# Pair products of an embedding tower: four of them moved into the row gather, and turned twins copied four at a time

## The chip, the cores and the metric

The kernel runs on all 8 NeuronCores of one Trainium2 chip, each core on its own 256 of 2048 batch rows, with no exchange between cores. The metric is the device time of one execution in microseconds, that of the slowest core.

## The reference, cut to what matters

Each batch row picks 32 rows of 64 numbers, one from each of 32 tables. For every one of the 496 pairs of fields (i < j), the row of field i goes through a 64x64 matrix of that pair and is multiplied into the row of field j. The 496 results and 16 dense numbers go through three dense layers.

```python
e = jnp.stack([tbl_0[ids[:, 0]], tbl_1[ids[:, 1]], ..., tbl_31[ids[:, 31]]], axis=1)   # 2048 x 32 x 64
left = jnp.einsum('bpd,pde->bpe', e[:, idx_i, :], W)                                    # W: 496 x 64 x 64
z = jnp.sum(left * e[:, idx_j, :], axis=-1)
h = jnp.concatenate([z, dense_ctx], axis=1)
h = jnp.maximum(h @ W_top1 + b_top1, 0.0)
h = jnp.maximum(h @ W_top2 + b_top2, 0.0)
y = h @ W_top3
```

Everything is float32.

## The kernel before, in words

A core's 256 rows are two tiles of 128 (t = 0, 1). Two neighbouring fields make a twin (m = 0 to 15), 128 columns wide. The program has two stages that follow each other, and a short tail.

**The gather.** GpSimd (POOL) issues 64 indirect DMAs (L262), two for each twin, in the order `ARRIVALS`: tile 0 from twin 15 down to 0, then tile 1. TensorE turns each twin that has landed into PSUM (`x_ps`, L384), and ScalarE copies it to `x` in SBUF (L281), one twin at a time; TensorE turns the next only when the copy of the one before is done. SyncE loads the weights meanwhile (L237 and on), in 15 pieces of two cells.

**The steps.** The 496 pairs are cut into cells, and these into 62 steps of one list, `STEPS`, that all engines walk in the same order. 30 steps are *flat* (15 cells, each once for a tile) and 32 are *tall* (16 cells, two halves each, both tiles at once). They alternate, flat then tall, up to the last few.

- A flat step: TensorE forms `left` = x times W, batch rows on partitions (L409; L402 for the cell "own"). VectorE multiplies by the gathered rows into a buffer of `flat` (L343). Of its 16 pairs ScalarE sums 9, one instruction each (L288, `ACT_PAIRS`); of the other 7, GpSimd adds halves and then quarters (L271, L274), and VectorE reduces what is left (L358), three steps later.
- A tall step: TensorE forms `left` with the pair's columns on partitions (L422), VectorE multiplies by `x` into `tall` (L351), and TensorE sums two such steps at a time with a matrix of zeros and ones (L435).

`left` has three slots in PSUM, so TensorE runs up to two steps ahead of VectorE: before step k it waits for the product of step k - 2. The first three steps are tighter (`CAREFUL`): each waits for the product of the step before it. When 8 flat cells are summed, TensorE turns their 128 columns of `z` (`turn_z`, L449) and ScalarE copies them (L297); that happens at the steps in `Z_FLAT_AT`, and for tall sums at those in `SUMS_AT` (L301).

**The tail.** The three dense layers (L454, L496, L500 and L502), with ScalarE and VectorE between them.

Before the change TensorE turns all 32 twins before it gives step 0, so no step starts until the last row of the gather has landed, though a flat step of tile 0 needs only some twins of tile 0.

Of the kernel before, what the change touches and what calls it, by code (L numbers as in the profile page):

```python
# [59 lines left out]

N_TALL = 16
# [8 lines left out]


def step_list():
    flat = [("flat", c, t) for c in range(len(FLAT_CELLS)) for t in range(TB)]
# [9 lines left out]
def flat_before(k):  # L88
    return sum(s[0] == "flat" for s in STEPS[:k])
# [13 lines left out]
NFLATS, NTALLS = 4, 6  # L103

ACT_PAIRS = 9

TURN = 2

CAREFUL = 3
H1_SLOT = (NSTEP - 4) % NLEFT  # L110
# [9 lines left out]


ARRIVALS = [(t, m) for t in range(TB) for m in range(NM - 1, -1, -1)]

# [11 lines left out]
SUMS_AT = {AT["tall", NTALL // TALL_CHUNKS * (c + 1) - 1] + NLEFT: c for c in range(TALL_CHUNKS - 1)}  # L135
Z_FLAT_AT = {AT["flat", CHUNK_CELLS * (c + 1) - 1, TB - 1] + 4: c for c in range(FLAT_CHUNKS - 1)}


def build():
# [14 lines left out]
    with ExitStack() as ctx:  # L154
# [95 lines left out]
        def _(pool):  # L250
# [9 lines left out]
            for i, (t, m) in enumerate(ARRIVALS):  # L260
                for f in (2 * m, 2 * m + 1):
# [3 lines left out]
                    ).then_inc(rows_loaded[i], 16)  # L265
            for k in range(NSTEP):
                if STEPS[k][0] == "flat":
                    n = flat_before(k)
                    pool.wait_ge(prod_ready, k + 1)
                    pairs = flat_products(k).rearrange("p (r d) -> p r d", d=D)[:, ACT_PAIRS:, :]  # L270
                    nc.gpsimd.tensor_tensor(pairs[:, :, 0:D // 2], pairs[:, :, 0:D // 2], pairs[:, :, D // 2:D],  # L271
                                            ALU.add).then_inc(halved, 1)
                    pool.wait_ge(halved, n + 1)
                    nc.gpsimd.tensor_tensor(pairs[:, :, 0:D // 4], pairs[:, :, 0:D // 4], pairs[:, :, D // 4:D // 2],  # L274
                                            ALU.add).then_inc(quartered, 1)

        @block.scalar
        def _(act):
            for i, (t, m) in enumerate(ARRIVALS):
                act.wait_ge(x_in_psum, i + 1)  # L280
                nc.scalar.activation(x[:, m, t, :], x_ps[:, i % K1, :], ACT.Copy).then_inc(x_ready, 1)  # L281

# [7 lines left out]

            for k in range(NSTEP):
# [24 lines left out]
        def _(dve):  # L316
            def multiply_flat(k):
# [3 lines left out]
                if n >= NFLATS:  # L321
                    dve.wait_ge(summed_by_act, n - NFLATS + 1)
                    dve.wait_ge(summed_by_dve, n - NFLATS + 1)
# [30 lines left out]
            def end_sums(k):  # L354
                t, c, at = z_place(k)
                dve.wait_ge(quartered, flat_before(k) + 1)
                pairs = flat_products(k).rearrange("p (r d) -> p r d", d=D)[:, ACT_PAIRS:, 0:D // 4]
                nc.vector.tensor_reduce(z[:, t, c, at + ACT_PAIRS:at + 16], pairs, AXIS.X, ALU.add).then_inc(summed_by_dve, 1)  # L358

            for k in range(NSTEP):  # L360
# [15 lines left out]
        def _(pe):  # L376
            pe.wait_ge(ident_ready, 1)
            w_seen = set()
            for i, (t, m) in enumerate(ARRIVALS):
                pe.wait_ge(rows_loaded[i], 32)  # L380
                if i:
                    pe.wait_ge(x_ready, i)
                pair = rows[:, t, 2 * m:2 * m + 2, :].rearrange("p f d -> p (f d)")
                nc.tensor.transpose(x_ps[:, i % K1, :], pair, ident[:, :]).then_inc(x_in_psum, 1)  # L384
            pe.wait_ge(x_ready, len(ARRIVALS))
            pe.wait_ge(picks_ready, 1)

            def wait_for_w(i):
# [51 lines left out]
            def turn_z(c):  # L440
                steps = TB * min(CHUNK_CELLS * (c + 1), len(FLAT_CELLS))
                pe.wait_ge(summed_by_act, steps)
                pe.wait_ge(summed_by_dve, steps)
# [108 lines left out]
```

## Time and profile before

| | us |
|---|---|
| median of 3 runs | 195.6 |
| lowest and highest run | 194.69, 196.59 |
| the profiled execution | 194.41 |
| its span on the slowest core (7) | 192.8 |
| spans of its cores | 186.2 to 192.8 |

The profiled execution is 1.6 us longer than the span of its slowest core and 1.2 us shorter than the median. The page's busy shares of the span are 56% for TensorE, 40% for VectorE, 42% for ScalarE and 49% for GpSimd; they are averages over stages that have nothing in common, and the stages have to be read one by one.

### The profile page before, as it was taken

The page shows a single profiled execution, that of the slowest core. Times are in us where ns is not written, and L with a number is a line of the kernel's source. Part 1 is how long each engine was busy: PE and PEld are TensorE (multiplying, and loading weights), DVE is VectorE, ACT ScalarE, POOL GpSimd, SP SyncE. Part 2 cuts the span into 40 slices and gives each one's busy share as a digit, 9 for nine tenths or more (in the row PEclk, how much of TensorE's full clock was granted, in tenths as well). Part 3 has the DMA queues.
Part 4 walks back from the last instruction along what each step waited for, and adds up shares of the span by engine and source line. Part 5 has one row for each costly group of instructions (what it writes and reads, how often), then busy time and mean ns, then how long its engine had stood idle before and what let it go on. Part 6 is the DMA issues. An engine that isn't in the chain of part 4 may idle for free.

```text
span 192.8 us, 3080 instructions; the slowest of 8 cores (186.2 to 192.8 us)
## 1 busy us (share of the span) xinstructions
PE 108.3 (56%) x856; PEld 67.0 (35%) x856; DVE 77.7 (40%) x95; ACT 80.7 (42%) x581; POOL 94.0 (49%) x133
## 2 busy tenths in 40 slices
PE   0001211221111111154059999999889999998995
PEld 0000100110000000012035554555657777786682
DVE  0000000000000000002039999999969999988011
ACT  0031111111111111104007989999996999974111
POOL 4777777777777777602004444444434444431000
PEclk9999999999999999999999999999999999999999
DMA  4999999711111111100000000000000000000000
GB/s 92 297 289 315 326 332 294 270 28 27 27 26 26 27 26 27 26 6 0 0 0 3 0 0 7 0 0 5 0 0 3 3 0 3 7 0 3 0 0 0
DMA packets 5506, 12.04 MB, mean 62 GB/s; under 512 B 2161, under 2 KB 2162, under 8 KB 5362
## 3 DMA queue, kind: packets, MB, share of 16 engines
q1 hardware_dynamic: 3442, 9.76, 15.7%
q0 software_dynamic: 2048, 2.10, 5.0%
q8 instruction: 7, 0.11, 0.2%
q14 instruction: 9, 0.07, 0.1%
HBM read 11.85 MB, written 0.00 MB: 61 GB/s over the span
## 4 chain that ended last, share of the span: by engine, by line
another core or an unknown queue 49%; PE 35%; issue 7%; DVE 7%; DVEq 0%; ACT 0%; ACTq 0%
PE left L422 11%; PE left L409 9%; PE sum_ps L435 6%; PE left L454 4%; DVE tall L351 3%; DVE flat L343 3%; PE left L402 2%; PE left L496 2%; DVE z L358 1%; PE x_ps L449 0%; PE left L500 0%; ACT h2T L311 0%; PE left L502 0%; ACT y_sb L313 0%
## 5 line engine op out<-in xcount | busy, mean ns | idle before, releaser
L288 ACT ACTIVATE flat<-flat 128x64 f32<-128x64 f32 x270 | 64.9, 242 | 23.7 <-DVE flat L343 23.7
L343 DVE TENSOR_TENSOR flat<-left,rows 128x1024 f32<-128x1024 f32 x30 | 36.4, 1214 | 90.9 <-remote 88.2
L262 POOL DMA_INDIRECT rows<-tbl,ids_sb x64 | 60.6, 946 | 18.5 <-issue 17.0
L384 PE MATMUL x_ps<-ident,rows 128*128 128x128 f32 x32 | 14.3, 446 | 69.2 <-DMA rows<-tbl,ids_sb 53.8
L288 ACT ACTIVATION_READ_ACCUMULATOR flat<-flat 128x1 f32 x270 | 50.4, 187 | 0.0
L271 POOL TENSOR_TENSOR flat<-flat 128x224 f32<-128x224 f32 x30 | 19.8, 660 | 56.3 <-DVE flat L343 56.3
L351 DVE TENSOR_TENSOR tall<-left,x 128x1024 f32<-128x1024 f32 x32 | 38.9, 1215 | 10.9 <-remote 7.6
L422 PE MATMUL left<-x,w 64*128 64x256 f32 x256 | 36.8, 408 | 4.0 <-DVE flat L343 3.4
L409 PE MATMUL left<-w,x 64*128 64x512 f32 (+2 forms) x192 | 32.3, 447 | 7.6 <-DVE tall L351 6.8
L281 ACT ACTIVATE x<-x_ps 128x128 f32<-128x128 f32 x32 | 8.9, 277 | 61.0 <-PE x_ps L384 34.9
L384 PEld LDWEIGHTS x_ps<-ident,rows 128*128 128x128 f32 x32 | 5.8, 182 | 77.4 <-issue 77.4
L422 PEld LDWEIGHTS left<-x,w 64*128 64x128 f32 x256 | 24.5, 195 | 18.1 <-issue 16.7
L409 PEld LDWEIGHTS left<-w,x 64*128 64x128 f32 x192 | 16.6, 194 | 12.9 <-issue 12.0
L435 PE MATMUL sum_ps<-tall,picks 128*32 128x256 f32 x256 | 16.9, 385 | 0.0
L274 POOL TENSOR_TENSOR flat<-flat 128x112 f32<-128x112 f32 x30 | 12.7, 423 | 4.6 <-POOL flat L271 0.5
L435 PEld LDWEIGHTS sum_ps<-tall,picks 128*32 128x32 f32 x256 | 6.8, 109 | 9.9 <-issue 6.6
L358 DVE TENSOR_REDUCE z<-flat 128x7 f32<-128x112 f32 x30 | 7.7, 257 | 0.0
L454 PE MATMUL left<-zT,w_sb 128*128 128x256 f32 x32 | 7.4, 386 | 0.0
L281 ACT ACT_TABLE_LOAD x1 | 1.3, 1283 | 12.7 <-issue 12.7
L454 PEld LDWEIGHTS left<-zT,w_sb 128*128 128x128 f32 x32 | 5.9, 190 | 1.5 <-issue 0.7
L371 DVE TENSOR_SCALAR h1T<-left,b_sb 128x256 f32<-128x256 f32 x2 | 0.9, 478 | 7.9 <-PE left L454 7.9
L402 PEld LDWEIGHTS left<-w_own_sb,x 64*128 64x128 f32 x64 | 3.9, 188 | 0.1
(26 smaller groups left out, 18.1 us busy)
## 6 DMA issues: line engine op xcount, KB each, us to landing
w<-w_cross SPq DMA_DIRECT2D x15, 512.0 KB, 6.3
rows<-tbl,ids_sb POOLq DMA_INDIRECT x64
w_sb<-w SPq DMA_DIRECT2D x1, 1024.0 KB
w_sb<-w SPq DMA_DIRECT2D x1, 512.0 KB
w_own_sb<-w_own SPq DMA_DIRECT2D x1, 256.0 KB
ids_sb<-ids SPq DMA_DIRECT2D x1, 32.0 KB, 1.7
z<-dense SPq DMA_DIRECT2D x1, 16.0 KB
w_sb<-w SPq DMA_DIRECT2D x1, 1.0 KB
```

Of the source, the lines that this page charges most:

```text
L262: pool.indirect_dma_start(rows[:, t, f, :], None, tables[f], bass.IndirectOffsetOnAxis(ap=ids[:, t, f:f + 1], axis=0),).then_inc(rows_load ...
L271: nc.gpsimd.tensor_tensor(pairs[:, :, 0:D // 2], pairs[:, :, 0:D // 2], pairs[:, :, D // 2:D], ALU.add).then_inc(halved, 1)
L274: nc.gpsimd.tensor_tensor(pairs[:, :, 0:D // 4], pairs[:, :, 0:D // 4], pairs[:, :, D // 4:D // 2], ALU.add).then_inc(quartered, 1)
L281: nc.scalar.activation(x[:, m, t, :], x_ps[:, i % K1, :], ACT.Copy).then_inc(x_ready, 1)
L288: last = nc.scalar.activation(pair, pair, ACT.Copy, accum_out=z[:, t, c, at + r:at + r + 1])
L343: nc.vector.tensor_tensor(out, factors, right, ALU.mult).then_inc(prod_ready, 1)
L351: nc.vector.tensor_tensor(tall[:, n % NTALLS, :].rearrange("p (h c) -> p h c", h=2), left[:, slot(k), :, :], right.unsqueeze(1).broadcast_ ...
L384: nc.tensor.transpose(x_ps[:, i % K1, :], pair, ident[:, :]).then_inc(x_in_psum, 1)
L409: last = nc.tensor.matmul(at[:, h, col:col + 2 * n * D], x[halves(h), m, t, :], w[halves(h), c, col:col + 2 * n * D], start=True, stop=True)
L422: last = nc.tensor.matmul(left[:, slot(k), h, u * ROWS:(u + 1) * ROWS], w[halves(h), i, col:col + P], x[halves(h), m, :, :].rearrange("p t ...
L435: last = nc.tensor.matmul(sum_ps[32 * g:32 * (g + 1), :, :].rearrange("p t n -> p (t n)"), picks[:, 30 - 2 * s:62 - 2 * s], tall[:, i % NT ...
L454: got = nc.tensor.matmul(h1_ps[:, q, :], w1[:, c, q * P:(q + 1) * P], zT[:, c, :, :].rearrange("p t n -> p (t n)"), start=first and q % 2 ...
```

## The change

Four flat steps of tile 0 leave the alternating list and become steps 0 to 3. TensorE gives them while the gather still runs, after it has turned 8, 14, 20 and 26 of the 32 twins; after the last of them it turns the remaining six, and then gives steps 4 to 61 as before. So that early cells exist, the cells are dealt out anew: the tall ones are now those with low twins, the flat ones are sorted so that those whose twins arrive first come first. The four early steps are the cells square(12, 14), row(11, 12), row(10, 12) and row(9, 12).

VectorE sums all 16 pairs of an early step itself, right behind its product, with one reduction of 128x1024; ScalarE and GpSimd leave these four out. ScalarE copies four turned twins with one instruction, and TensorE waits for a copy once in four twins. The careful start reaches to step 6: steps 1 to 6 each wait for the product of the step before.

The flat and tall counts stay at 30 and 32, and the list behind the early steps has 26 flat and 32 tall ones. In four places of it two tall steps stand side by side. The first turn of `z` moves from step 34 to 31, the first copy of the tall sums from 34 to 36.

```diff
-TALL_CELLS = ROW_CELLS[:N_TALL]
-FLAT_CELLS = ROW_CELLS[N_TALL:] + OTHER_CELLS + [("own",)]
+NEARLY, EARLY_FROM, EARLY_EVERY = 4, 8, 24
+TALL_CELLS = ROW_CELLS[-N_TALL:]
+FLAT_CELLS = sorted(ROW_CELLS[:-N_TALL] + OTHER_CELLS, key=first_twin, reverse=True) + [("own",)]
...
+XGROUP = 4
+def arrived(c, t):
+    return 1 + ARRIVALS.index((t, first_twin(FLAT_CELLS[c])))
+EARLY = [("flat", c, 0) for c in range(NEARLY)]
+EARLY_AT = [EARLY_FROM + n * EARLY_EVERY // 4 for n in range(NEARLY)]
...
-    places = [n * (NSTEP - 4) // (NFLAT - 1) for n in range(NFLAT)]
-    return [flat.pop(0) if k in places else tall.pop(0) for k in range(NSTEP)]
+    places = [NEARLY + n * (NSTEP - NEARLY - 4) // (len(flat) - 1) for n in range(len(flat))]
+    return EARLY + [flat.pop(0) if k in places else tall.pop(0) for k in range(NEARLY, NSTEP)]
...
         @block.scalar
-            for i, (t, m) in enumerate(ARRIVALS):
+            for i in range(len(ARRIVALS) // XGROUP):
+                t, m = ARRIVALS[XGROUP * (i + 1) - 1]
                 act.wait_ge(x_in_psum, i + 1)
-                nc.scalar.activation(x[:, m, t, :], x_ps[:, i % K1, :], ACT.Copy).then_inc(x_ready, 1)
+                nc.scalar.activation(x[:, m:m + XGROUP, t, :], x_ps[:, :, :], ACT.Copy).then_inc(x_ready, 1)
...
             def end_sums(k):
+                if k < NEARLY:
+                    dve.wait_ge(prod_ready, k + 1)
+                    nc.vector.tensor_reduce(z[:, t, c, at:at + 16], pairs, AXIS.X, ALU.add).then_inc(summed_by_dve, 1)
...
-                if k >= 3 and STEPS[k - 3][0] == "flat":
+                if k < NEARLY:
+                    end_sums(k)
+                elif k >= NEARLY + 3 and STEPS[k - 3][0] == "flat":
                     end_sums(k - 3)
...
         @block.tensor
             for k in range(NSTEP):
-                if k < CAREFUL and k:
+                if k < NEARLY:
+                    turn_x(EARLY_AT[k - 1] if k else 0, EARLY_AT[k])
+                    pe.wait_ge(x_ready, -(-arrived(*STEPS[k][1:]) // XGROUP))
+                if k == NEARLY:
+                    turn_x(EARLY_AT[-1], len(ARRIVALS))
+                    pe.wait_ge(x_ready, len(ARRIVALS) // XGROUP)
+                if 0 < k < NEARLY + CAREFUL:
                     pe.wait_ge(prod_ready, k)
```

`turn_x(first, last)` is the loop that turned all twins before, for a part of them: it waits for each twin's rows, and for a copy at every fourth.

## Rows read from the trace of the kernel before

**Rows 1.** The cores: span of each and its mean granted TensorE clock.

```profile
core 0: 188.7 us, clock 1.000
...
core 6: 190.7 us, clock 1.000
core 7: 192.8 us, clock 1.000
```

**Rows 2.** Timeline, core 7, end of the gather: start, duration, engine, line, names.

```profile
68.28 0.45 PE L384 MATMUL x_ps<-ident,rows 128*128 128x128 f32 x1 [1.92 <-DMA rows<-tbl,ids_sb]
...
80.32 0.94 POOL L262 DMA_INDIRECT rows<-tbl,ids_sb  x1 [0.27 <-issue]
...
83.03 0.44 PE L384 MATMUL x_ps<-ident,rows 128*128 128x128 f32 x1 [2.06 <-DMA rows<-tbl,ids_sb]
83.57 0.28 ACT L281 ACTIVATE x<-x_ps 128x128 f32<-128x128 f32 x1 [2.22 <-PE x_ps L384]
...
84.20 2.08 PE L409 MATMUL left<-w,x 64*128 64x512 f32 x4 [0.73 <-ACT x L281]
```

**Rows 3.** Timeline, core 7, the first two steps behind the gather.

```profile
88.16 1.23 DVE L343 TENSOR_TENSOR flat<-left,rows 128x1024 f32<-128x1024 f32 x1 [88.16 <-remote]
...
89.64 2.08 PE L422 MATMUL left<-x,w 64*128 64x256 f32 x8 [3.36 <-DVE flat L343]
...
97.00 1.23 DVE L351 TENSOR_TENSOR tall<-left,x 128x1024 f32<-128x1024 f32 x1 [7.62 <-remote]
```

**Rows 4.** Timeline of VectorE, core 0, the same two steps.

```profile
88.71 1.23 DVE L343 TENSOR_TENSOR flat<-left,rows 128x1024 f32<-128x1024 f32 x1 [88.71 <-PE left L409]
92.37 1.23 DVE L351 TENSOR_TENSOR tall<-left,x 128x1024 f32<-128x1024 f32 x1 [2.44 <-PE left L422]
```

**Rows 5.** Chain that ended last, core 7, four steps: start, duration, what.

```profile
104.77 1.00 PE sum_ps L435 x16
105.77 1.06 PE left L422 x8
106.84 0.86 PE left L409 x4
107.69 0.93 PE left L422 x8
108.62 1.02 PE left L409 x4
```

**Rows 6.** Timeline of VectorE, core 7, the same stretch.

```profile
106.03 1.21 DVE L343 TENSOR_TENSOR flat<-left,rows 128x1024 f32<-128x1024 f32 x1
107.16 1.21 DVE L351 TENSOR_TENSOR tall<-left,x 128x1024 f32<-128x1024 f32 x1
108.29 0.26 DVE L358 TENSOR_REDUCE z<-flat 128x7 f32<-128x112 f32 x1
108.46 1.21 DVE L343 TENSOR_TENSOR flat<-left,rows 128x1024 f32<-128x1024 f32 x1
```

**Rows 7.** Groups by line and shape: count, busy us, mean ns, idle before and releaser.

```profile
L288 ACT ACTIVATE flat<-flat 128x64 f32<-128x64 f32 x270 | 64.9, 242 | 23.7 <-DVE flat L343 23.7
...
L281 ACT ACTIVATE x<-x_ps 128x128 f32<-128x128 f32 x32 | 8.9, 277 | 61.0 <-PE x_ps L384 34.9 <-issue 26.1
...
L358 DVE TENSOR_REDUCE z<-flat 128x7 f32<-128x112 f32 x30 | 7.7, 257 | 0.0
...
L301 ACT ACTIVATE zT<-sum_ps 128x256 f32<-128x256 f32 x1 | 0.4, 365 | 0.0
```

**Rows 8.** Timeline of GpSimd, core 0, after the first product.

```profile
90.09 0.65 POOL L271 TENSOR_TENSOR flat<-flat 128x224 f32<-128x224 f32 x1 [6.41 <-DVE flat L343]
90.88 0.42 POOL L274 TENSOR_TENSOR flat<-flat 128x112 f32<-128x112 f32 x1
```

**Rows 9.** Timeline of GpSimd, core 7, the stretch of rows 6.

```profile
107.38 0.66 POOL L271 TENSOR_TENSOR flat<-flat 128x224 f32<-128x224 f32 x1 [1.20 <-DVE flat L343]
108.18 0.42 POOL L274 TENSOR_TENSOR flat<-flat 128x112 f32<-128x112 f32 x1
```

More of the change, by code:

```diff
@@ L59, in cell_pairs, with first_twin @@
     return [(2 * m + h, j) for h in range(2) for m, a, n in pieces(s) for j in range(2 * a, 2 * (a + n))]
+def first_twin(s):
+    return 0 if s[0] == "own" else min(m for m, a, n in pieces(s))
 N_TALL = 16
+NEARLY, EARLY_FROM, EARLY_EVERY = 4, 8, 24
 CHUNK_CELLS = P // 16
-TALL_CELLS = ROW_CELLS[:N_TALL]
-FLAT_CELLS = ROW_CELLS[N_TALL:] + OTHER_CELLS + [("own",)]
+TALL_CELLS = ROW_CELLS[-N_TALL:]
+FLAT_CELLS = sorted(ROW_CELLS[:-N_TALL] + OTHER_CELLS, key=first_twin, reverse=True) + [("own",)]
 W_CELLS = FLAT_CELLS[:-1] + TALL_CELLS
@@ L74 @@
 NSTEP = NTALL + NFLAT
+XGROUP = 4
+ARRIVALS = [(t, m) for t in range(TB) for m in range(NM - 1, -1, -1)]
+def arrived(c, t):
+    return 1 + ARRIVALS.index((t, first_twin(FLAT_CELLS[c])))
+EARLY = [("flat", c, 0) for c in range(NEARLY)]
+EARLY_AT = [EARLY_FROM + n * EARLY_EVERY // 4 for n in range(NEARLY)]
+assert all(-(-arrived(c, t) // XGROUP) * XGROUP <= at <= len(ARRIVALS) for (_, c, t), at in zip(EARLY, EARLY_AT))
 def step_list():
-    flat = [("flat", c, t) for c in range(len(FLAT_CELLS)) for t in range(TB)]
+    flat = [s for s in (("flat", c, t) for c in range(len(FLAT_CELLS)) for t in range(TB)) if s not in EARLY]
     tall = [("tall", n) for n in range(NTALL)]
-    places = [n * (NSTEP - 4) // (NFLAT - 1) for n in range(NFLAT)]
-    return [flat.pop(0) if k in places else tall.pop(0) for k in range(NSTEP)]
+    places = [NEARLY + n * (NSTEP - NEARLY - 4) // (len(flat) - 1) for n in range(len(flat))]
+    return EARLY + [flat.pop(0) if k in places else tall.pop(0) for k in range(NEARLY, NSTEP)]
 STEPS = step_list()
@@ L105 @@
 ACT_PAIRS = 9
+CAREFUL = 3
 TURN = 2
-CAREFUL = 3
 H1_SLOT = (NSTEP - 4) % NLEFT
@@ L119, in slot_free @@
     return k - NLEFT + 1 if k < NSTEP - 1 else NSTEP - 2
-ARRIVALS = [(t, m) for t in range(TB) for m in range(NM - 1, -1, -1)]
 W_PIECES = [2] * 15
@@ L135 @@
 SUMS_AT = {AT["tall", NTALL // TALL_CHUNKS * (c + 1) - 1] + NLEFT: c for c in range(TALL_CHUNKS - 1)}
-Z_FLAT_AT = {AT["flat", CHUNK_CELLS * (c + 1) - 1, TB - 1] + 4: c for c in range(FLAT_CHUNKS - 1)}
+LAST_FLAT = [max(AT["flat", i, t] for i in range(CHUNK_CELLS * c, min(CHUNK_CELLS * (c + 1), len(FLAT_CELLS)))
+                 for t in range(TB)) for c in range(FLAT_CHUNKS)]
+Z_FLAT_AT = {max(LAST_FLAT[c], NEARLY) + 4: c for c in range(FLAT_CHUNKS - 1)}
+assert sorted(Z_FLAT_AT.values()) == list(range(FLAT_CHUNKS - 1))
 def build():
@@ L265, in _ @@
                     ).then_inc(rows_loaded[i], 16)
-            for k in range(NSTEP):
+            for k in range(NEARLY, NSTEP):
                 if STEPS[k][0] == "flat":
-                    n = flat_before(k)
+                    n = flat_before(k) - NEARLY
                     pool.wait_ge(prod_ready, k + 1)
@@ L289, in add_up @@
                 last.then_inc(summed_by_act, 1)
-            for k in range(NSTEP):
+            for k in range(NEARLY, NSTEP):
                 if STEPS[k][0] == "flat":
@@ L321, in multiply_flat @@
                 if n >= NFLATS:
-                    dve.wait_ge(summed_by_act, n - NFLATS + 1)
+                    if n - NFLATS >= NEARLY:
+                        dve.wait_ge(summed_by_act, n - NFLATS - NEARLY + 1)
                     dve.wait_ge(summed_by_dve, n - NFLATS + 1)
@@ L355, in end_sums @@
                 t, c, at = z_place(k)
-                dve.wait_ge(quartered, flat_before(k) + 1)
-                pairs = flat_products(k).rearrange("p (r d) -> p r d", d=D)[:, ACT_PAIRS:, 0:D // 4]
-                nc.vector.tensor_reduce(z[:, t, c, at + ACT_PAIRS:at + 16], pairs, AXIS.X, ALU.add).then_inc(summed_by_dve, 1)
+                pairs = flat_products(k).rearrange("p (r d) -> p r d", d=D)
+                if k < NEARLY:
+                    dve.wait_ge(prod_ready, k + 1)
+                    nc.vector.tensor_reduce(z[:, t, c, at:at + 16], pairs, AXIS.X, ALU.add).then_inc(summed_by_dve, 1)
+                else:
+                    dve.wait_ge(quartered, flat_before(k) - NEARLY + 1)
+                    nc.vector.tensor_reduce(z[:, t, c, at + ACT_PAIRS:at + 16], pairs[:, ACT_PAIRS:, 0:D // 4],
+                                            AXIS.X, ALU.add).then_inc(summed_by_dve, 1)
             for k in range(NSTEP):
@@ L378, in _, with turn_x @@
             w_seen = set()
[L379 to L385, printed above, removed]
-            pe.wait_ge(picks_ready, 1)
+            pe.wait_ge(picks_ready, 1)
+            def turn_x(first, last):
+                for i in range(first, last):
+                    t, m = ARRIVALS[i]
+                    pe.wait_ge(rows_loaded[i], 32)
+                    if i and i % XGROUP == 0:
+                        pe.wait_ge(x_ready, i // XGROUP)
+                    pair = rows[:, t, 2 * m:2 * m + 2, :].rearrange("p f d -> p (f d)")
+                    turned = nc.tensor.transpose(x_ps[:, m % XGROUP, :], pair, ident[:, :])
+                    if i % XGROUP == XGROUP - 1:
+                        turned.then_inc(x_in_psum, 1)
             def wait_for_w(i):
@@ L440, in turn_z @@
             def turn_z(c):
-                steps = TB * min(CHUNK_CELLS * (c + 1), len(FLAT_CELLS))
-                pe.wait_ge(summed_by_act, steps)
+                steps = flat_before(LAST_FLAT[c]) + 1
+                pe.wait_ge(summed_by_act, steps - NEARLY)
                 pe.wait_ge(summed_by_dve, steps)
```

## The prediction, made before the changed kernel ran

> **What bounds the kernel now.** I read the spans of the cores first, then the timeline of the slowest core, then the chain of work that ended last, and only then the groups by line, because a busy share over the whole span mixes a stage that waits for gathers with one that computes.
>
> The timeline of core 7 falls into two parts. GpSimd issues one gather every 0.94 + 0.27 = 1.21 us, back to back, so a twin takes 2.43 us to issue. The last twin is turned at 83.03, copied by 83.57 + 0.28 = 83.85, and the first step begins at 84.20 [rows 2]. Up to there 43% of the span has gone and no product has been formed; TensorE, VectorE and ScalarE idle through most of it. The reader is to see that the gather is paced by GpSimd's issue and by nothing that the three other engines do.
>
> Then come three serial steps. On core 0 the second product starts 3.66 us behind the first: 1.23 of VectorE, 2.08 of TensorE and the latencies between [rows 2, 4]. On core 7 it starts 8.84 us behind it, and the first starts 1.88 us after TensorE's end (84.20 + 2.08 = 86.28) [rows 2, 3]. So core 7 has some 5.2 + 1.9 = 7.1 us that core 0 has not. The trace puts that wait down to "remote", which means that nothing recorded on this core released it. It is the likely reason why core 7 stands at 192.8 and core 0 at 188.7 [rows 1].
>
> In the long stretch behind, the chain is TensorE alone: 1.00 for the sums of two tall steps, 1.06 and 0.93 for two tall steps, 0.86 and 1.02 for two flat ones, 4.87 us for four steps without a gap [rows 5]. VectorE goes at the same pace: a flat product takes it 1.13 from start to start, a tall one 1.13, the reduction 0.17, together 2.43 for two steps [rows 6]. The two engines tie. ScalarE's nine sums take 9 x 0.242 = 2.18 of the 2.43 [rows 7].
>
> **The change part by part.**
>
> *Four flat steps leave the computing stage.* For TensorE a flat step in the chain is (0.86 + 1.02) / 2 = 0.94, so four are 3.8 us. For VectorE one is 1.13 + 0.17 = 1.30, so four are 5.2. Which of the two counts depends on who is last over what remains. Behind the gather stand 30 flat and 32 tall steps now, 26 and 32 afterwards. TensorE: 26 x 0.94 + 32 x 0.995 + 16 x 1.00 = 72.3; VectorE: 26 x 1.30 + 32 x 1.13 = 70.0 [rows 5, 6]. With the flat steps thinned out TensorE is the later one, so I take 3.8. The low end is four of the shorter rows, 4 x 0.86 = 3.4; the high end is VectorE's 5.2.
>
> *The same steps among the gathers.* Each costs TensorE 2.08 us there, the price of the first step [rows 2], then 1.23 of VectorE, and one reduction of 128x1024, which the trace does not have. Its nearest rows are the reduction of 112 columns, 0.257, and the product of 1024, 1.21, which gives 1.05 ns a column and so 1.21 us; nine times the small one would be 2.35 [rows 6, 7]. A step is thus done in 4.5 to 5.7 us, and between two early steps lie six twins, 14.6 us. Behind TensorE's 2.08 are queued the turns of the following twins; one turn (0.45) and one early step make 2.53 in a twin's 2.43, and the next twin makes that up. The last early step comes behind twin 26, at 68.28, which is 14.7 us ahead of the last turn. The cover is the gather, so the cost is nothing; without that cover it would be the whole 5 us of the last step. The waits that they add (for the copies of their own twins, for the product before) are for events several twins old. No SyncE transfer is moved, and GpSimd's gathers stand behind no wait.
>
> *ScalarE and GpSimd leave the four out.* That takes 36 sums of 0.242 from ScalarE and eight adds from GpSimd. Neither is in the chain [rows 5], so it is worth nothing.
>
> *Copies of four twins.* Most of them lie between gathers. The last one is on the path: the first step behind the gather waits for it. A copy of 128 columns takes 0.277 and one of 256 takes 0.365, so 0.09 for each further 128, and 0.54 for 512 [rows 7]; 0.26 more than now. The bounds are 0.09 more (as for 256) and 0.83 more (four whole copies). Within a group TensorE no longer waits, and the next group's first turn comes 2.43 us later, when the copy is long done.
>
> *The careful start* is the same three steps (flat, tall, flat) as now, and costs the same. The last four steps have the same kinds too.
>
> The sum is -3.8 + 0.26 = -3.5 us. The profiled execution's 194.41 becomes 190.9; its span of 192.8, 189.3. The median of the runs is 1.2 above the profiled time, so **192.1**. With the bounds (-5.1 and -2.6) this case runs from 190.5 to 193.0. It leaves the 7.1 us of "remote" where they are, which is a choice: the profiled execution and all three runs lie within 194.4 and 196.6, so it looks like something that is there each time, and I have no row that ties it to an instruction.
>
> **The rivals.**
>
> *The remote wait goes as well.* For it: it stands before VectorE's first two products on core 7, and a later stretch shows none [rows 3, 6]; if it belongs to those, it moves into the gather and is hidden. Against it: core 0 has the same first products and no such wait [rows 4], and a disturbance from outside would meet steps 4 and 5 instead. If it goes, core 7 falls to 185.7 and the slowest is another one: 188.7 as on core 0, or 190.7 if core 6 keeps all that it has [rows 1]. From 188.7: less 3.5, plus 1.6 outside the span, plus 1.2 to the median, is **188.0**; from 190.7 it is 190.0.
>
> *Half of the gain is given back at the pairs of tall steps.* In four places two tall steps now follow each other, with the sums behind them: TensorE then needs 1.06 + 1.00 for work that takes VectorE 1.13, and VectorE, which ties with it elsewhere, falls behind for good if it idles there. The idle time could be the 0.9 between these two. Half of it in each of four places is 1.8: **193.9**, within 1%. Against it: VectorE has 70.0 us of work to TensorE's 72.3, so it has 2.3 to spare.
>
> *VectorE holds up the gathers: slower.* Now no product is formed while GpSimd issues; afterwards four are, with their long reductions. If GpSimd stands still for as long as VectorE works, each early step puts 1.23 + 1.21 = 2.4 us into the stage that sets everything, four of them 9.8 us: **201.9**. From 0.9 us of hold in each step (3.5 / 4) nothing is left of the gain, and from 1.4 on it is slower by over 1%. Against it: GpSimd's adds take 0.65 and 0.42 on core 0 while VectorE does nothing (89.94 to 92.37), and 0.66 and 0.42 on core 7 beside a tall product and a reduction [rows 4, 6, 8, 9]. So these two kinds of instruction do not slow GpSimd's adds. That its issue of a gather is equally untouched, no row shows. The Trainium skill (SBUF — State Buffer, section "SBUF: two separate sides") warns of just this: while VectorE runs an instruction in a mode that takes both ports, GpSimd can't write the descriptors of its DMAs and the transfer seems blocked; by it the time would be the 201.9 if these instructions were of that kind. The same page's list of what takes the shared ports leaves tensor_reduce out on trn2 and has for tensor_tensor only the case of two inputs in SBUF, and `left` is in PSUM. No row of this trace shows a gather issued beside either.
>
> **How the numbers follow.** About 1% (2.0 us) is what a measurement of this kernel tells from no change. The forecast, 192.1, gets 0.61: its terms are counted from rows that repeat through the whole stage. The remote wait going as well gets 0.20, the gain half given back 0.12, the gathers held up 0.07. Faster by over 1% means below 193.6: the first two cases, 0.81. Within 1% is the third, 0.12; slower the fourth, 0.07. The range takes in the first three, from 187.8 to 194.2, and leaves out the fourth and the far ends of the others.
>
> **What would show it right or wrong.** In the changed kernel's trace four VectorE products with reductions of 128x1024 stand among the gathers, six twins apart and the last near 71 us (68.28 + 0.45 + 2.08), and GpSimd's issue still goes at 1.21. The last turn is still near 83 on core 7, and step 4 begins some 0.3 later than step 0 did. From there to the end it takes 3.8 us less, with TensorE in the chain at 4.87 for four steps. If the last turn comes later than 83 by several us, the gathers were held up. If core 7 has no wait of several us before its products behind the gather and all cores end within about 2 us, the remote wait went. If VectorE shows gaps at each pair of tall steps, the third case holds. I would be wrong altogether if TensorE's steps behind the gather got longer, for instance by running for longer at the price of the first steps, 2.08 against 0.86 to 1.06 [rows 2, 5].

## The result: slower, because of one die only

| | before | after |
|---|---|---|
| median of the runs on one chip, us | 196.1 | 201.3 |
| ratio, with its 95% interval | | 1.0285 (1.0239 to 1.0330) |
| the profiled execution, its slowest span | 194.41, 192.8 | 199.53, 197.6 |

The median of before is over four runs; the slow one of them, 207.4, is left out of the ratio. The forecast was 192.1 with a range up to 194.2. The spans of the cores say at once that this is two results in one; they answer to [rows 1].

```profile
core 0: 195.6 us, clock 1.000
core 1: 197.0 us, clock 0.983
...
core 6: 182.7 us, clock 1.000
core 7: 180.3 us, clock 1.000
```

Cores 4 to 7 end at 180.3 to 183.7, where the quicker die of before had 186.2 to 188.7: 5 to 6 us earlier. Cores 0 to 3 end at 195.6 to 197.6, where the later die of before had 189.6 to 192.8: 5 to 6 us later. The granted clock is 0.98 to 1.00 on both, so it doesn't tell them apart. In the kernel before, too, one die was the later one (192.8 against 188.7). Which die that is seems to go with the chip: in the traces below it is cores 4 to 7 on two chips and cores 0 to 3 on the third, whatever the kernel. It is cores 4 to 7 in the profile of before and cores 0 to 3 here; on which chip these two were taken is not on record. I call it the late die, whatever its number, and the other one the quick die.

**On the quick die the change does what it should.** The timeline of core 7 after, at the first early step, has VectorE's product and the reduction of 128x1024 standing beside the gathers:

```profile
29.37 0.94 POOL L285 DMA_INDIRECT rows<-tbl,ids_sb  x1 [0.27 <-issue]
...
30.58 0.94 POOL L285 DMA_INDIRECT rows<-tbl,ids_sb  x1 [0.27 <-issue]
31.50 1.23 DVE L368 TENSOR_TENSOR flat<-left,rows 128x1024 f32<-128x1024 f32 x1 [31.50 <-PE left L445]
...
31.79 0.94 POOL L285 DMA_INDIRECT rows<-tbl,ids_sb  x1 [0.27 <-issue]
32.83 1.22 DVE L384 TENSOR_REDUCE z<-flat 128x16 f32<-128x1024 f32 x1
33.00 0.94 POOL L285 DMA_INDIRECT rows<-tbl,ids_sb  x1 [0.27 <-issue]
```

GpSimd's issue stays at 1.21 us from start to start under both. Next, the end of the gather on the same core; it answers to [rows 2, 3].

```profile
82.78 0.45 PE L420 MATMUL x_ps<-ident,rows 128*128 128x128 f32 x1 [1.88 <-DMA rows<-tbl,ids_sb]
83.32 0.60 ACT L305 ACTIVATE x<-x_ps 128x512 f32<-128x512 f32 x1 [8.99 <-PE x_ps L420]
84.17 2.08 PE L445 MATMUL left<-w,x 64*128 64x256 f32 x8 [0.94 <-ACT x L305]
86.43 1.23 DVE L368 TENSOR_TENSOR flat<-left,rows 128x1024 f32<-128x1024 f32 x1 [13.03 <-PE left L445]
...
90.09 1.22 DVE L376 TENSOR_TENSOR tall<-left,x 128x1024 f32<-128x1024 f32 x1 [2.44 <-PE left L458]
```

Step 4 begins at 84.17, step 0 did at 84.20. The second product comes 3.66 us behind the first, as on core 0 before [rows 4]; the waits of 88.16 and 97.00 are gone from core 7, but only because core 7 lies on the quick die here. Behind 97 us VectorE runs almost without a gap, also where two tall steps stand side by side (107.47 and 108.78 in its timeline, which answers to [rows 6]).

```profile
106.34 1.21 DVE L368 TENSOR_TENSOR flat<-left,rows 128x1024 f32<-128x1024 f32 x1
107.47 1.21 DVE L376 TENSOR_TENSOR tall<-left,x 128x1024 f32<-128x1024 f32 x1
108.60 0.25 DVE L387 TENSOR_REDUCE z<-flat 128x7 f32<-128x112 f32 x1
108.78 1.21 DVE L376 TENSOR_TENSOR tall<-left,x 128x1024 f32<-128x1024 f32 x1
```

TensorE's chain there still has its 0.86 to 1.06 for a step and 1.00 for two sums, as in [rows 5]. The groups by line of core 7 give the two sizes that had to be estimated: 1.22 for the long reduction and 0.60 for a copy of four; ScalarE's sums are unchanged [rows 7].

```profile
L312 ACT ACTIVATE flat<-flat 128x64 f32<-128x64 f32 x234 | 56.4, 242 | 20.6 <-DVE flat L368 20.5
...
L384 DVE TENSOR_REDUCE z<-flat 128x16 f32<-128x1024 f32 x4 | 4.9, 1220 | 0.4
L305 ACT ACTIVATE x<-x_ps 128x512 f32<-128x512 f32 x8 | 4.8, 598 | 57.2 <-PE x_ps L420 57.2
```

**On the late die TensorE's results arrive late.** This is the timeline of core 3 after, the slowest, from the first early step on: TensorE's matmuls, ScalarE's copies and VectorE's products, and the weight loads (PEld) of the first step.

```profile
29.89 1.36 PEld L445 LDWEIGHTS left<-w,x 64*128 64x128 f32 x8 [0.22 <-issue]
29.89 2.08 PE L445 MATMUL left<-w,x 64*128 64x256 f32 x8
...
42.35 0.60 ACT L305 ACTIVATE x<-x_ps 128x512 f32<-128x512 f32 x1 [11.70 <-remote]
...
43.68 2.08 PE L445 MATMUL left<-w,x 64*128 64x512 f32 x4
...
59.09 1.23 DVE L368 TENSOR_TENSOR flat<-left,rows 128x1024 f32<-128x1024 f32 x1 [24.46 <-remote]
...
66.38 1.09 PE L420 MATMUL x_ps<-ident,rows 128*128 128x128 f32 x4 [20.00 <-issue]
67.39 2.08 PE L445 MATMUL left<-w,x 64*128 64x512 f32 x4
77.31 0.60 ACT L305 ACTIVATE x<-x_ps 128x512 f32<-128x512 f32 x1 [11.08 <-remote]
...
87.52 1.22 DVE L368 TENSOR_TENSOR flat<-left,rows 128x1024 f32<-128x1024 f32 x1 [25.87 <-remote]
```

The four turns of 66.38 take 1.09 us by TensorE's own record and are over at 67.47, but ScalarE's copy, which waits for nothing else, starts at 77.31, 9.8 us later. The step of 67.39 is over at 69.47 and its product starts at 87.52, 18 us later. VectorE and ScalarE are idle in between. "Remote" is the word for exactly this: the wait ends while nothing on the core has just ended. Step 4's product falls at 103.94 on this core and at 86.43 on core 7. So 17.5 us are lost here. On the other hand core 3's first products behind the gather, at 103.94 and 107.59, are 3.65 apart, so the 7.1 us that the late die lost there before are gone. With the 5 us of gain behind, 17.5 - 7.1 - 5 = 5.4 are left, and the spans show 5 to 6.

### The profile page after: what moved, and what is told of

It reads as the page before. It is cut to its first block, busy times and chain, and to the rows that moved or that the text cites. A ratio compares the mean times of both kernels' runs of the same rounds, so it can differ in the third digit from the quotient of the medians.

```text
span 197.6 us, 2916 instructions; the slowest of 8 cores (180.3 to 197.6 us)
## 1 busy us (share of the span) xinstructions
PE 108.5 (55%) x856; PEld 67.6 (34%) x856; DVE 82.5 (42%) x95; ACT 67.8 (34%) x485; POOL 89.7 (45%) x125
## 4 chain that ended last, share of the span: by engine, by line
PE 44%; issue 27%; another core or an unknown queue 20%; ACT 5%; DVE 3%; DVEq 0%; ACTq 0%
PE left L458 15%; PE left L445 12%; PE sum_ps L471 8%; PE left L490 4%; ACT x L305 2%; PE left L438 2%; PE left L538 2%; DVE flat L368 2%; PE x_ps L420 1%; ACT flat L312 1%; DVE tall L376 1%; ACT L305 1%; PE x_ps L485 0%; PE left L542 0%
## 5 line engine op out<-in xcount | busy, mean ns | idle before, releaser
L312 ACT ACTIVATE flat<-flat 128x64 f32<-128x64 f32 x234 | 56.3, 242 | 20.3 <-DVE flat L368 20.3
L420 PE MATMUL x_ps<-ident,rows 128*128 128x128 f32 x32 | 11.3, 439 | 81.6 <-issue 40.5
L294 POOL TENSOR_TENSOR flat<-flat 128x224 f32<-128x224 f32 x26 | 17.2, 661 | 67.0 <-DVE flat L368 67.0
L312 ACT ACTIVATION_READ_ACCUMULATOR flat<-flat 128x1 f32 x234 | 43.7, 187 | 0.0
L445 PE MATMUL left<-w,x 64*128 64x256 f32 (+2 forms) x192 | 36.2, 492 | 2.4 <-DVE tall L376 1.5
L458 PE MATMUL left<-x,w 64*128 64x256 f32 x256 | 35.6, 402 | 1.7 <-DVE flat L368 1.7
L305 ACT ACTIVATE x<-x_ps 128x512 f32<-128x512 f32 x8 | 4.8, 597 | 75.1 <-remote 39.7
L297 POOL TENSOR_TENSOR flat<-flat 128x112 f32<-128x112 f32 x26 | 11.0, 422 | 3.7
L387 DVE TENSOR_REDUCE z<-flat 128x7 f32<-128x112 f32 x26 | 6.7, 259 | 0.0
L384 DVE TENSOR_REDUCE z<-flat 128x16 f32<-128x1024 f32 x4 | 4.9, 1220 | 0.4
```

Source lines behind the costliest of these rows:

```text
L305: nc.scalar.activation(x[:, m:m + XGROUP, t, :], x_ps[:, :, :], ACT.Copy).then_inc(x_ready, 1)
L312: last = nc.scalar.activation(pair, pair, ACT.Copy, accum_out=z[:, t, c, at + r:at + r + 1])
L420: turned = nc.tensor.transpose(x_ps[:, m % XGROUP, :], pair, ident[:, :])
L445: last = nc.tensor.matmul(at[:, h, col:col + 2 * n * D], x[halves(h), m, t, :], w[halves(h), c, col:col + 2 * n * D], start=True, stop=True)
L458: last = nc.tensor.matmul(left[:, slot(k), h, u * ROWS:(u + 1) * ROWS], w[halves(h), i, col:col + P], x[halves(h), m, :, :].rearrange("p t ...
```

## The experiments

Fifteen kernels ran on three chips, each beside the kernel before, whose median was 194.7 to 195.6. Where I give spans they are those of the slowest core of each die, the median over the runs, the late die second.

### The parts of the change: e1_no_early and e2_copy_single

e1 keeps the copies of four and the new order of cells, without early steps; e2 keeps the early steps, with copies one at a time.

```diff
-NEARLY, EARLY_FROM, EARLY_EVERY = 4, 8, 24      # e1
+NEARLY, EARLY_FROM, EARLY_EVERY = 0, 8, 24
...
-XGROUP = 4                                      # e2
+XGROUP = 1
...
```

> The changed kernel with no early steps (NEARLY = 0): cells dealt out anew and copies of four stay, all 62 steps stand behind the gather again. Theory A (TensorE of one die falls into a far slower state when the first product matmuls come among sparse work, and stays there until about 92 to 96 us): the slow stretch starts only with step 0 near 84, as before the change, so one die ends 4 to 6 us later than the other, transposes among the gathers are never late, and the time is that of the kernel before plus 0.3 for the copy: 196. Theory B (copies of four, or the new deal of cells, bring the waits): the waits of 10 to 20 us among the gathers stay, 201.

> The changed kernel with turned twins copied one at a time, as before the change; the early steps stay. Theory A (the early steps bring the slow die): as slow as the changed kernel or more, since each slow turn now also waits for its own copy, 201 to 208. Theory B (the copies of four bring the long waits): the gain of the early steps shows on all cores, 187 to 191.

e1: ratio 1.0051 (1.0023 to 1.0080); 188.9 and 194.4, before 188.9 and 193.4. The copies of four and the new order of cells cost nothing on the quick die and 1 us on the late one. e2: 1.0586 (1.0547 to 1.0624); 183.4 and 204.4, before 188.4 and 193.4. So the early steps with single copies bring 5.0 us on the quick die and cost 11 on the late one, which is later than with copies of four (after: 199.3). The loss belongs to the early steps.

### Any extra work on TensorE: e5_one_burst, e3_before_fill, e4_after_fill, e10_turn_burst, e11_zero_burst, e7_spread

All but e7 give TensorE idle work that nobody waits for. In the kernel before, e5 adds four matmuls once, behind twin 8; e10 adds eight turns there, e11 the burst of e5 on zeros; in the trace each of the three bursts is 16 recorded instructions. e3 adds two matmuls behind every twin, e4 the same to the kernel after. e7 cuts each early step of the kernel after into quarters, one behind each twin from the sixteenth on.

```diff
                 nc.tensor.transpose(x_ps[:, i % K1, :], pair, ident[:, :]).then_inc(x_in_psum, 1)
+                fill(4 if i == 7 else 0)        # e5: matmul of 128x256 into sum_ps; e3, e4: fill(2)
```

> The kernel before, with four extra matmuls of 128x256 on TensorE behind twin 8 of the gather, into PSUM that nobody reads; no early step, no work of VectorE among the gathers. Theory A: the burst alone puts one die into the slow state at about 32 us; transposes there take 2.7 us instead of 0.45, the turns fall behind the gather, and the time is 200 to 215 with spans of that die 10 to 20 us over the other's. Theory C (it needs VectorE's products or reductions beside GpSimd's gathers): nothing happens, 196, both dies as before.

> The kernel before, with two extra matmuls of 128x256 on TensorE behind every twin of the gather, so that TensorE is never idle for long ahead of step 0; their result is read by nobody. Theory A, first form (a jump from sparse to dense work is what brings the slow state): the jump is gone, no die is slow at step 0, spans of all cores lie within 2.5 us and the time is 190 to 191. Theory A, second form (any denser work among the gathers brings it): one die is slow from about 15 us on and the time is over 205. Theory C: 196.

> The changed kernel, with two extra matmuls of 128x256 behind every twin of the gather. Theory A, first form: no slow die, early steps hidden on all eight cores, 184 to 186 (all cores like the undisturbed die of the changed kernel, 180 to 184, plus 1.6). Second form: one die slow as in the changed kernel or more, 201 or over. Theory C: 201, as the changed kernel.

> The kernel before with eight extra turns back to back behind twin 8, into PSUM that nobody reads: a burst of some 2 to 3 us of TensorE, but of turns, not of products. If the length of a burst is what brings the slow state: as with the burst of four matmuls, 202, one die slow from 32 us on. If it is the products: 195, turns never late.

> The kernel before with the same burst of four matmuls of 128x256 behind twin 8, on zeros in both operands. If the slow state hangs on what the products' data make TensorE draw: 195, no slow turns. If it hangs on the instructions alone: 202, one die slow from 32 us on.

> The changed kernel with the same four early steps cut into quarters: behind each of the twins 16 to 31 TensorE gives two matmuls of 128 columns (one for each half), about 0.5 us, in place of a whole step of 2.1 us behind every sixth. If it is the length of a burst that brings the slow state: no slow die, all cores like the undisturbed die of the changed kernel, 183 to 187. If any product matmul among the gathers brings it: one die slow from about 45 us to 93 us, 198 to 206.

| | us | quick die, late die |
|---|---|---|
| e5 | 202.4 | 188.3, 200.9 |
| e10 | 202.4, ratio 1.0393 | 189.0, 200.8 |
| e11 | 203.0 | 189.0, 201.4 |
| e3 | 223.7 | 187.6, 222.2 |
| e4 | 220.2 | 182.5, 218.2 |
| e7 | 210.1, ratio 1.0784 | 183.4, 208.1 |

One burst of 3.5 us at 30 us, with no product, no VectorE work and even no data but zeros, costs the late die 7 to 8 us, and the quick die nothing. The granted clock is not the cause: in e10 it is 1.000 on all cores; in e5's trace core 2, on the quick die, has it at the lower of its two levels (1.2 of 2.4 GHz) from 40 to 90 us and loses nothing, while cores 6 and 7 keep 1.000 and are late. In e3's profile the mean is lower on the late die (0.81 to 0.83) than on the quick one (0.90 to 0.93), in e4's too, so part of these two losses may be the clock's. ScalarE's copies on core 4 of e5 show its form (timeline; the burst ends at 33.8):

```profile
84.03 0.28 ACT L281 ACTIVATE x<-x_ps 128x128 f32<-128x128 f32 x1 [2.23 <-remote]
86.83 0.28 ACT L281 ACTIVATE x<-x_ps 128x128 f32<-128x128 f32 x1 [2.52 <-remote]
89.63 0.28 ACT L281 ACTIVATE x<-x_ps 128x128 f32<-128x128 f32 x1 [2.52 <-remote]
91.74 0.28 ACT L281 ACTIVATE x<-x_ps 128x128 f32<-128x128 f32 x1 [1.83 <-PE x_ps L391]
93.83 0.28 ACT L281 ACTIVATE x<-x_ps 128x128 f32<-128x128 f32 x1 [1.81 <-PE x_ps L391]
94.80 0.28 ACT L281 ACTIVATE x<-x_ps 128x128 f32<-128x128 f32 x1 [0.69 <-PE x_ps L391]
```

They come 2.80 us apart from 39.23 to 89.63, where twins arrive every 2.50, and catch up only behind the gathers. A turn is two recorded instructions, a weight load and a matmul (waits are not counted), so this is 1.40 us for each; on core 5 the copies are 2.91 apart, 1.455. e3 has ten recorded instructions in a twin, and its copies on core 4 come 14.0 us apart (40.60, 54.60, 68.61): 1.40 again. In the kernel after, core 3's signals from 42.35 to 77.31 cover 24 instructions (eight turns and a step of eight): 35.0 / 24 = 1.46, as on core 5. That reads as a price for each instruction, and it fits e7, which was dearer than either case I had expected: its quarters have the columns of the four early steps, but 128 instructions in place of 40.

### How long it lasts: e6_long_plain, e6_long_burst, e9_burst_pause

e6 gathers the last eight twins twice, which makes the gather some 20 us longer, without and with the burst of e5. e9 has the burst and lets GpSimd write buffers that nobody reads 18 times behind the last gather, with step 0 waiting for that.

```diff
+                if i >= 24:                                        # e6, GpSimd
+                    for f in (2 * m, 2 * m + 1):
+                        pool.indirect_dma_start(again[:, i - 24, f % 2, :], None, tables[f], ...)
...
+            for r in range(NPAUSE):                                # e9, GpSimd; NPAUSE = 18
+                nc.gpsimd.memset(pause[:, r % 2, :], 0.0).then_inc(paused, 1)
...
+            pe.wait_ge(paused, NPAUSE)                             # e9, TensorE, ahead of step 0
```

> The same longer gather without the burst, so step 0 starts near 104 us. Theory D: the dies are alike at steps 0 and 1, no wait of several us before VectorE's first two products, spans within 3 us, about 210. Theory E: one die is slow at steps 0 and 1 as in the kernel before, 4 to 6 us between the dies, about 214.

> The kernel before with one burst of four matmuls behind twin 8, and with 16 gathers more: the last eight twins of tile 1 are gathered twice, the second time into a buffer that nobody reads, so the gather ends some 19 us later. With one burst alone (e5_one_burst) the slow turns began at 32 us and ended at 91 to 94 us, in every kernel so far. Theory D (the slow state ends at a fixed time from the start of the execution): turns become fast again at 91 to 94 us here as well; the turns then catch up, and the time is that of a 19 us longer gather, 210 to 213, with little between the dies. Theory E (it ends with the gather, or with the other die's dense steps): slow turns go on to about 111 to 114 us, one die ends 12 us behind the other, 219 to 223.

> The kernel before with one burst behind twin 8, and with a pause: between its last gather and the steps GpSimd writes an unused buffer 18 times (some 17 us, no DMA), and TensorE gives step 0 only then. Gathers end at 81 to 84 us as before, dense steps of the undisturbed die start some 17 us later. If the slow state ends with the gathers (about 10 us behind them), the turns of the slow die become fast again at 91 to 94 us, as with the burst alone. If it ends when the other die's steps run, they stay at 2.8 to 2.9 us to the last one, and steps 0 and 1 of that die are slow too; the turns then end near 98 to 102 us.

e6_long_plain took 214.2, ratio 1.0987 (1.0948 to 1.1026). Its steps 0 and 1 stand 20 us later than in the kernel before (88.71 on core 0 [rows 4]), and the late die has its wait there all the same: on core 0 the products start at 108.83 and 115.36, 6.53 apart, and on core 4, on the quick die, 3.66. So the wait goes with the gathers, not with the time since the start. e6_long_burst took 217.7 and 231.7, too far apart for a price. In its trace (of the 231.7) core 0's copies come 2.80 apart up to 85.88 and are level with the twins again from 90.81 on, while gathers still run but a twin arrives only every 5 us.

e9 took 207.1, ratio 1.0638 (1.0598 to 1.0678), and its dies end together (205.1 and 205.6). The timeline of its core 5, on the late die:

```profile
93.64 0.28 ACT L288 ACTIVATE x<-x_ps 128x128 f32<-128x128 f32 x1 [2.63 <-remote]
...
96.54 0.28 ACT L288 ACTIVATE x<-x_ps 128x128 f32<-128x128 f32 x1 [2.62 <-remote]
...
97.50 0.28 ACT L288 ACTIVATE x<-x_ps 128x128 f32<-128x128 f32 x1 [0.69 <-PE x_ps L398]
...
104.22 1.23 DVE L350 TENSOR_TENSOR flat<-left,rows 128x1024 f32<-128x1024 f32 x1 [104.22 <-PE left L425]
...
107.88 1.23 DVE L358 TENSOR_TENSOR tall<-left,x 128x1024 f32<-128x1024 f32 x1 [2.43 <-PE left L438]
```

The pace of 2.9 ends at 96.5 although no step has been given on either die, and steps 0 and 1 at 104 are 3.66 apart as on the quick die. So the "remote" wait of the kernel before, 7.1 us on core 7 [rows 3], is the same thing: it vanishes when the steps wait until the gathers are some 20 us past.

### What it is: e13_tiny_burst, e15_vector_burst, e14_half_turns

Three readings were left: a price by columns, a slower TensorE, or a short supply of instructions. e13 gives TensorE 64 recorded instructions of 16 columns at twin 8; e15 leaves TensorE as before and gives VectorE 64 small memsets there; e14 has the burst of e5 and turns only every second twin from then on.

```diff
+                fill(16 if i == 7 else 0)                          # e13: matmul of 16 columns
...
+            dve.wait_ge(x_ready, 8)                                # e15, VectorE
+            for r in range(64):
+                nc.vector.memset(specks[:, r, :], 0.0)
...
+                if i >= 8 and i % 2 == 0:                          # e14, TensorE, with fill(4) as in e5
+                    continue
```

> Sixteen matmuls of 16 columns each (64 recorded instructions, weight loads counted, hardly 1 us of columns) behind twin 8, nothing else. Theory A, on the one die TensorE is short of instructions while the gathers run: it holds some number of them in hand, and behind those one comes about each 1.4 us, whatever its size. Then on the slow die the first 15 to 30 of the 64 run at full speed and the rest at about 1.4 us each, so that the burst lasts 45 to 65 us where the other die needs under 8, the copies behind it come at their slow pace of 2.8 to 2.9 us until the gathers are over, and the slow die ends 20 to 40 us late (210 to 230). Theory B, TensorE is slowed by its work in columns: the burst has a sixteenth of the columns per instruction of the first burst and the time stays near 195. Theory C, any burst switches a state in which a turn takes 2.8 us: as the burst of sixteen instructions, 202, and the burst itself is done in a few us.

> TensorE as before; VectorE, which has nothing to do under the gathers, is given 64 memsets of 16 elements behind the copy of twin 8. Theory A1, the whole die is short of instructions, for every engine: on the slow die the first few of the 64 run at their own pace (under 0.1 us each) and the others at one in a microsecond or so, and VectorE is still at them when the gathers end; the kernel ends up to 10 us later if they last beyond 95 us. Theory A2, only TensorE is short: the 64 are done within 8 us on every core and the time is that of the kernel before, 195. Should TensorE's own copies on that die fall behind too, the two share one supply.

> The one burst of four matmuls behind twin 8, and from twin 9 on only every second twin is turned (the other twelve turns are left out, their places in x hold old data). TensorE then wants 2 instructions in some 5 us. Theory A, a supply of one instruction in about 1.4 us: it delivers 3.5 in 5 us, so TensorE is no longer behind: on the slow die the copies follow the arriving twins two by two as on the other, and by the last twin there is stock for steps 0 and 1, which are late by under 2 us instead of 7; the slow die ends within 2 us of the other. Theory C, a state in which TensorE executes slower until the gathers are over: each turn still takes its 2.65 to 2.8 us and steps 0 and 1 are as late as before, 194 to 196 us for the kernel.

e13 took 223.3 (188.6 and 221.7). Not the columns, then: 64 instructions of nearly no work are the dearest burst of all. But the burst itself didn't go as I had expected. The timeline of its core 4, TensorE and ScalarE:

```profile
29.59 6.85 PE L383 MATMUL sum_ps<-w,ident 128*128 128x16 f32 x32
...
36.28 0.45 PE L391 MATMUL x_ps<-ident,rows 128*128 128x128 f32 x1
...
91.90 0.28 ACT L281 ACTIVATE x<-x_ps 128x128 f32<-128x128 f32 x1 [61.72 <-remote]
92.32 0.45 PE L391 MATMUL x_ps<-ident,rows 128*128 128x128 f32 x1 [55.59 <-ACT x L281]
92.87 0.28 ACT L281 ACTIVATE x<-x_ps 128x128 f32<-128x128 f32 x1 [0.69 <-PE x_ps L391]
```

TensorE runs all 64 in 6.85 us, as on the quick die (6.85 on core 0), and the turn of twin 9 right behind, at 36.28. ScalarE copies that turn at 91.90 (its wait of 61.72 is put down to "remote"). So TensorE is neither slow nor short of instructions: it works ahead, and what is late by 55 us is the news that it has finished. That falsified a short supply of instructions for TensorE. What is left is a narrow way by which finished instructions get out.

e15 took 196.9 (188.0 and 195.3, before 194.0). VectorE's timeline on core 4:

```profile
30.32 0.67 DVE L320 MEMSET specks<- 128x16 f32 x22 [30.32 <-issue]
31.75 0.07 DVE L320 MEMSET specks<- 128x16 f32 x1 [0.76 <-issue]
33.15 0.07 DVE L320 MEMSET specks<- 128x16 f32 x1 [1.33 <-issue]
34.53 0.07 DVE L320 MEMSET specks<- 128x16 f32 x1 [1.32 <-issue]
```

and on core 0, on the quick die:

```profile
31.07 1.49 DVE L320 MEMSET specks<- 128x16 f32 x51 [31.07 <-ACT x L282]
32.92 0.42 DVE L320 MEMSET specks<- 128x16 f32 x13 [0.37 <-issue]
```

On the late die 22 memsets run at 0.03 us each and every further one 1.40 us behind the last (1.455 on core 5), up to the end of the gathers; on the quick die all 64 are done in 2.3 us. So it is not TensorE alone. (By itself e15 does not tell a short supply from a full way out; e13 does, for TensorE.) All this is as if each of these two engines had room for some twenty finished instructions on that die and, while the gathers run, got rid of one in 1.40 us. VectorE stands still when the room is full; TensorE runs further ahead. The two don't share the room: in e15 ScalarE's copies of the turns keep level with the twins, the last of them on core 4 at 85.78, as before.

e14 leaves twelve turns out. Its profile (spans 189.4 and 194.0, 195.59 us) bears out a part. Its copies are level with the arriving twins again from 41 us on, where e5's stay behind to the end, so a lighter load does recover. On core 4 step 1 comes 4.68 us behind step 0, hardly late; on core 5 10.24, where I had expected under 2 us of delay. Two further executions took 206.6 and 207.3, with granted clocks down to 0.75 on that die. I don't rest anything else on it.

### A version without early steps: e12_careful1

```diff
-CAREFUL = 3
+CAREFUL = 1
```

> The kernel before without its careful start (CAREFUL = 1): TensorE gives steps 0, 1 and 2 one after the other, into three slots. On an undisturbed die steps 1 and 2 start 3.5 us sooner in all, 3 us less. If denser work at that point makes the slow state last longer, the slow die loses more than that, 196 to 205; if its end is set from elsewhere, the slow die gains some 1 to 3 us as well, 192 to 194.

The kernel before with TensorE free to run ahead from the first step took 192.97 to 193.48 in four of six executions, where the kernel before took 194.4 to 195.4 in six of seven beside it; in the two others (197.8 and 198.2) the quick die had lost time too, so I give no ratio. In the four the quick die gains 5 us (188.9 to 183.8), the late one 1.5 (193.1 to 191.6), whose core 7 still waits until 96.98. It is the quickest of all that ran.

## Why the prediction was wrong

The step that failed is in *the same steps among the gathers*: "The cover is the gather, so the cost is nothing." I had counted TensorE's time there (2.53 us of work in a twin's 2.43, made up by the next) and found it idle.

The right count is of instructions. On the late die the engine hands over one in 1.40 to 1.455 us; a twin's two turn instructions come every 2.43 to 2.50 us, so they need 2.80 to 2.91 and already outrun that way out. In the kernel before the room for some twenty carried them to the end.

That can be counted on the kernel before. On core 7 64 instructions of turns need 64 x 1.455 = 93 us and are given in 71 (12.5 to 83.5), so about 15 are still waiting; the 8 of step 0 just overflow the room, and the 16 of step 1 far more. On core 4, at 1.40 and with its last turn 2 us later, about 12 wait, and step 0's product is on time there: its matmuls end at 86.41 + 2.08 = 88.49. Step 0 has four matmuls [rows 2] and as many weight loads, step 1 eight of each. The timelines of before, step 1's weight loads on core 7 and step 0's product on core 4:

```profile
89.61 1.38 PEld L422 LDWEIGHTS left<-x,w 64*128 64x128 f32 x8 [4.90 <-issue]
...
88.60 1.23 DVE L343 TENSOR_TENSOR flat<-left,rows 128x1024 f32<-128x1024 f32 x1 [88.60 <-PE left L409]
```

The four early steps add 40 instructions, 16 for the first at 30 us and 8 for each of the others. From 42 us on signals are late until some 10 us behind the gathers; step 4 pays the 17.5 us.

The second fault has the same root. I saw the 7.1 us of "remote" on core 7 and chose to carry them along as a fixed cost, since no row tied them to an instruction. They were this effect, visible before the change: one die late, 1.9 us at the first product and 5.2 at the second [rows 3, 4]. The rival in which they go away with the first products had it the wrong way round, since steps moved into the gather meet more of it, not less. And the waits "for events several twins old" are no shelter where the news of an event takes 10 to 18 us.

Point by point, the rest:

- *Four flat steps leave the computing stage*, -3.8: mis-sized. The quick die gained 5.0 (188.4 to 183.4 in e2 and e7), nearer VectorE's 4 x 1.30 = 5.2, the upper bound, than TensorE's 3.8. Behind 97 us on core 7 TensorE's chain has no gap and VectorE's named waits are 2.3 us together, so the two still tie; taking TensorE's rows because its sum was longer was the wrong choice by the size of the gain, but no run shows by itself which of them sets the pace.
- *Copies of four*, +0.26: right. Step 0 of e1 begins 1.39 us behind the last turn on core 0, step 0 of the kernel before 1.18, so 0.2; the copy took 0.60 for the 0.54 estimated.
- *The reduction of 128x1024*: 1.22 for the 1.21 estimated.
- *Half given back at pairs of tall steps*: no gap inside the four pairs on core 7; the one wait right behind a pair is 0.74 us, where TensorE also turns `z`.
- *VectorE holds up the gathers*: no. The issue went on at 1.21 us beside product and reduction. This is also what the list in the Trainium skill (SBUF — State Buffer, section "SBUF: two separate sides") makes of these two kinds of instruction, and the trace now shows it.
- *TensorE's first steps run for longer*: they take 2.08 as before, and the chain behind has its 0.86 to 1.06.

What stays open is which piece of hardware the way out is, and why it is narrow on one die while gathers run. The size of its room is known only roughly. In e6_long_plain 26 instructions go in on core 0 from the last turn at 105.46 to the end of step 1's matmuls at 112.39 and about 5 leave, so 21 want a room of some 20, and the product is 2.9 us late, the price of two.

One candidate can't be told from the others here. Every execution, timed ones too, came with the span and granted clock of each core, so each one was recorded by the profiler, and instruction records may themselves be what queues up. The traces hold one thing that speaks for it: beside the instructions they list semaphore events, those of landing DMAs among them. In each of the 17 traces a core of the quick die has 1990 to 2311 of them and a core of the late die 789 to 902, and the missing ones lie under the gathers: before, from 20 to 80 us, core 7 has 13 or 14 in each 10 us where core 0 has 133 to 324; from 110 to 160 us both have 33 to 35. So the late die, and it alone, also lacks records while the gathers run. That makes "remote" and "issue" weak words on that die, since the profile infers them from these events.

The Trainium skill (NOTIFIC — the notification-queue block, section "7.1 Overflow: three behaviours, one of which stalls the engine") says that this block holds back its producers rather than lose a record inside it, which would look like the late signals; where the missing events were lost no trace tells. Its section "10. Constraints, capacities, measured rates" says that emitting a record costs the engine no cycles; if records are the cause, the 1.40 us for each on the late die are against that. No run here was without recording, so none shows whether the loss would be there.

## What to carry to other kernels

Idle engine time under a gather was free room on one die here and not on the other: count what the added work puts through each shared path, instructions as well as microseconds, on the worst core. A "remote" wait that appears on all cores of one die and on none of the other is a mechanism to be found before work is moved next to it, and if the traces of that die also lack most semaphore events, the recording itself is a suspect; a burst of idle work on the engine in question, placed there, prices it in one run. And where two engines tie, carry the price of a removed step for both: here the gain came out near the dearer one.

## What the runs showed of the hardware that was not expected

- While indirect gathers run, and some 10 us beyond, TensorE and VectorE of one die, here called late, hand over finished instructions at one per 1.40 us (even cores) or 1.455 us (odd cores), in executions that the profiler records; on the quick die nothing of the kind. The mean granted clock is 0.98 to 1.00 in the profiles of after, e13 and e15.
- Some 20 finished instructions fit in front of that (22 memsets on VectorE). TensorE ran 64 and a turn in one go without standing still.
- A matmul's record can lie 55 us ahead of the moment when another engine learns of it, so TensorE's own timeline shows nothing of the delay; only the waits of those that depend on it do.
- In the traces of that die most semaphore events are missing while the gathers run: 796 to 836 on a core before, against 2052 or 2053 on the quick die.
